# Silu on ScalarE straight from PSUM, and an output projection that accumulates on transposed tokens

**Trace summary.** One profiled execution on the slowest core, in us unless ns is written; L12 is line 12 of the kernel. 1 busy time (PEld: TensorE's weight loads), 2 busy tenths in 40 slices (PEclk: granted clock), 3 DMA queues, 4 the chain that ended last, 5 costly groups with the idle time before them and its releaser, 6 DMA issues.

```text
span 164.5 us, 3024 instructions
## 1 busy us (share of the span) xinstructions
PE 156.2 (95%) x1156; PEld 122.8 (75%) x1156; DVE 94.7 (58%) x176; ACT 48.0 (29%) x105; POOL 54.7 (33%) x129
## 2 busy tenths in 40 slices
PE   5899999999999999999999999999999999999980
PEld 5575876866676896578887787887888888878860
DVE  0424387556797946768437686844868445643242
ACT  0503124431425135115226136124313221032100
POOL 5008801303263504464106325502643105540011
PEclk9999999999999999999999999999999999999997
DMA  5999999900000000000000000000000000000000
GB/s 157 257 246 248 229 339 387 379 20 0 0 2 8 0 0 4 0 8 4 32 0 0 4 32 0 4 32 0 0 32 6 32 0 0 32 4 32 0 32 32
DMA packets 5633, 10.67 MB, mean 65 GB/s; under 512 B 751, under 2 KB 4436, under 8 KB 5364
## 3 DMA queue, kind: packets, MB, share of 16 engines
q1 hardware_dynamic: 5146, 10.07, 20.7%
q10 hardware_dynamic: 474, 0.41, 0.9%
HBM read 9.27 MB, written 1.21 MB: 64 GB/s over the span
## 4 chain that ended last, share of the span: by engine, by line
PE 83%; DVE 6%; DMA 3%; POOL 3%; issue 2%; SPq 0%; ACT 0%; POOLq 0%
PE bank_s L571 19%; PE bank_z L588 19%; PE bank_z L465 5%; PE bank_p L480 3%; PE bank_s L508 3%; DMA x_rows<-in_x 3%; PE bank_s L439 3%; PE bank_w L522 3%; PE bank_s L566 3%; PE bank_p L454 2%; PE bank_p L481 2%; PE bank_o L537 2%; PE bank_w L588 2%; PE bank_o L538 2%; PE bank_w L526 2%; PE bank_z L454 2%
## 5 line engine op out<-in xcount | busy, mean ns | idle before, releaser
L571 PE MATMUL bank_s<-hnT,w 128*128 128x256 f32 (+1 forms) x160 | 35.2, 363 | 0.0
L588 PE MATMUL bank_z<-w,act 128*128 128x256 f32 (+1 forms) x144 | 33.6, 381 | 0.0
L571 PEld LDWEIGHTS bank_s<-hnT,w 128*128 128x128 f32 x160 | 28.9, 190 | 5.0
L588 PEld LDWEIGHTS bank_z<-w,act 128*128 128x128 f32 (+1 forms) x144 | 25.1, 182 | 4.7 <-issue 0.4
L862 DVE SCALAR_TENSOR_TENSOR act<-th,bank_s 128x512 f32<-128x512 f32 (+1 forms) x20 | 13.0, 648 | 20.2 <-ACT th L726 20.1
L355 POOL TENSOR_TENSOR rstd<-var,exponents 128x3 f32<-128x3 f32 (+1 forms) x10 | 8.9, 891 | 42.8 <-DVE var L846 42.8
L726 ACT ACTIVATE th<-bank_s 128x512 f32<-128x512 f32 (+1 forms) x20 | 11.3, 565 | 32.3 <-PE bank_s L571 32.3
L833 DVE RECIPROCAL recip<-bank_w 128x222 f32<-128x222 f32 (+1 forms) x11 | 16.4, 1495 | 1.2 <-PE bank_w L526 1.2
L465 PE MATMUL bank_z<-xT,wT 128*128 128x288 f32 x48 | 12.9, 415 | 0.0
L710 ACT ACTIVATE phi_q<-bank_p 128x222 f32<-128x222 f32 (+1 forms) x11 | 3.9, 351 | 29.7 <-PE bank_p L490 29.7
L720 ACT ACTIVATE probs<-bank_s 111x888 f32<-111x888 f32 (+1 forms) x11 | 9.8, 888 | 9.1 <-PE bank_s L508 9.1
(11 more groups left out here) (113 smaller groups left out, 243.7 us busy)
## 6 DMA issues: line engine op xcount, KB each, us to landing
x_rows<-in_x SPq DMA_DIRECT2D x5, 576.0 KB, 11.5
q<-in_L_ffn_fc_q SPq DMA_DIRECT2D x2, 1024.0 KB, 19.1
s<-in_L_ffn_fc_scales SPq DMA_DIRECT2D x2, 1024.0 KB, 21.3
out<-fin SPq DMA_DIRECT2D x9, 128.0 KB, 1.7
x_rows<-in_x SPq DMA_DIRECT2D x2, 288.0 KB, 4.5
w_rows<-in_L_tok_W SPq DMA_DIRECT2D x2, 256.0 KB, 6.7
w_rows<-in_L_tok_W ACTq DMA_DIRECT2D x1, 256.0 KB, 2.9
wvp<-in_L_attn_Wv SPq DMA_DIRECT2D x1, 256.0 KB, 8.5
```

Source lines behind the costliest of these rows:

```text
L571: last = mm(block[:, i], w1[:, e, f * 128:(f + 1) * 128], hnT[p % 2][:, e, 0:n], start=False, stop=(i == 1 and e == E2 - 1))
L588: last = mm(z_bank(b)[0:w, 0:D], act2[:, f, in_pair(b)], w2[:, f, :], start=(f == 0), stop=(f == FB - 1))
```

**Starting point.**

| what | before |
|---|---|
| time, median of 3 | 166.48 us (166.31 to 167.93) |
| the profiled execution | 166.23 us, span 164.5 us |
| TensorE matmul busy | 156.2 us (95%) |
| VectorE busy | 94.7 us (58%) |
| ScalarE busy | 48.0 us (29%) |
| GpSimd busy | 54.7 us (33%) |
| chain that ended last | TensorE 83%, VectorE 6%, DMA 3%, GpSimd 3% |
| granted TensorE clock, mean | 0.993 |

**Computes.**

```python
h = tokens(x) + pos                                   # [32, 37, 256]
paths = sigmoid(h @ Wp + bp)                          # 8 heads, depth 5
attn = softmax(masked(cumprod(agree(paths)).sum(-1) / 5))
h = layernorm(h + (attn @ (h @ Wv)) @ Wo)
y = (layernorm(h) * ln_gamma + ln_beta) @ w1 + fc1_bias      # 1024 hidden
h = layernorm(h + 0.5 * (silu(y) @ w2 + fc2_bias))
```

**Modification.** fc1_bias is loaded as eight further rows of the vectors that are transposed into per-partition columns. A hidden block is four products alone. ScalarE applies Silu with the bias column, 256 columns at a time, and writes the activations; tanh, the VectorE step and GpSimd's `own_block` are gone. The activation table is exchanged by hand: Silu ahead of the hidden blocks, Exp ahead of the next exponentials. The output projection begins with transposes of hT into its bank, and the products with Wo accumulate on them; its wait for ctxT now stands behind the transposes.

```diff
-        N_VEC = 4 * E2
+        N_VEC = 4 * E2 + FB
+        b1_col = vec_cols[:, 4 * E2:N_VEC]
...
-        BIAS_COLS = 2 * 128 + HD
-        own_block = sb("own_block", [BIAS, FQ, PAIR], BF16)
...
             def attention_out(b):
                 w = width(b)
                 done = (first_token(b) + w - 1) // R + 1
+                if b > 0:
+                    pe.wait_ge(hnT_ready, b)
+                for e in range(E2):
+                    mm(bank_o[0:w, e * 128:(e + 1) * 128], hT[:, e, tokens_of(b)], ident[:], start=(e == 0), stop=False,
+                       is_transpose=True)
                 pe.wait_ge(ctxT_ready, done)
                 if b == 0:
                     pe.wait_ge(wo_in, 16)
-                else:
-                    pe.wait_ge(hnT_ready, b)
-                mm(bank_o[0:w, 0:D], ctxT[:, 0, tokens_of(b)], wo[:, 0, :], start=True, stop=False)
-                mm(bank_o[0:w, 0:D], ctxT[:, 1, tokens_of(b)], wo[:, 1, :], start=False, stop=False)
-                mm(bank_o[0:w, 0:128], hT[:, 0, tokens_of(b)], ident[:], start=False, stop=False)
-                mm(bank_o[0:w, 128:D], hT[:, 1, tokens_of(b)], ident[:], start=False, stop=True).then_inc(attn_psum, 1)
+                mm(bank_o[0:w, 0:D], ctxT[:, 0, tokens_of(b)], wo[:, 0, :], start=False, stop=False)
+                mm(bank_o[0:w, 0:D], ctxT[:, 1, tokens_of(b)], wo[:, 1, :], start=False, stop=True).then_inc(attn_psum, 1)
...
                 block = hidden_block(p, j)
-                mm(block, bias_parts[:, (j // 2) * 128:(j // 2 + 1) * 128],
-                   own_block[:, 2 * (j % 2):2 * (j % 2) + 2, 0:n], start=True, stop=False)
                 for i in range(2):
                     f = 2 * j + i
                     for e in range(E2):
-                        last = mm(block[:, i], w1[:, e, f * 128:(f + 1) * 128], hnT[p % 2][:, e, 0:n], start=False,
-                                  stop=(i == 1 and e == E2 - 1))
+                        last = mm(block[:, i], w1[:, e, f * 128:(f + 1) * 128], hnT[p % 2][:, e, 0:n], start=(e == 0),
+                                  stop=(e == E2 - 1))
...
-            def tanh_of(p, j):
+            def silu_of(p, j):
                 act.wait_ge(y_psum, 4 * p + j + 1)
-                if 4 * p + j > 1:
-                    act.wait_ge(act_ready, 4 * p + j - 1)
-                act.activation(th[j % 2][:, :, 0:pair_width(p)], hidden_block(p, j), ACT.Tanh, scale=0.5).then_inc(th_ready, 1)
+                if p > 0:
+                    act.wait_ge(z_psum, 4 * p)
+                for i in range(2):
+                    f = 2 * j + i
+                    last = act.activation(act2[:, f, 0:pair_width(p)], hidden_block(p, j)[:, i], ACT.Silu,
+                                          bias=b1_col[:, f:f + 1])
+                last.then_inc(act_ready, 1)
...
                 phi_columns(a)
+                if a - 1 in HIDDEN_AT:
+                    act.preload_act_table(ACT.Exp)
                 exponentials(a)
...
                 if a in HIDDEN_AT:
+                    act.preload_act_table(ACT.Silu)
                     for j in range(4):
-                        tanh_of(HIDDEN_AT[a], j)
+                        silu_of(HIDDEN_AT[a], j)
...
-            def silu(p, j):
-                dve.wait_ge(th_ready, 4 * p + j + 1)
-                if p > 0:
-                    dve.wait_ge(z_psum, 4 * p)
-                n = pair_width(p)
-                stt(out=act2[:, 2 * j:2 * j + 2, 0:n], in0=th[j % 2][:, :, 0:n], scalar=1.0, in1=hidden_block(p, j),
-                    op0=ALU.add, op1=ALU.mult).then_inc(act_ready, 1)
...
-                stt(out=res[0:w, :], in0=z_bank(b)[0:w, 0:D], scalar=0.125, in1=carry[b % 4][0:w, :], op0=ALU.mult,
+                stt(out=res[0:w, :], in0=z_bank(b)[0:w, 0:D], scalar=0.25, in1=carry[b % 4][0:w, :], op0=ALU.mult,
```

More of the change, by code:

```diff
@@ L164, in vit_block @@
         BIAS = 32 * PARTS
-        BIAS_COLS = 2 * 128 + HD
[L166 to L170, removed]
-        own_block = sb("own_block", [BIAS, FQ, PAIR], BF16)
+        bias_f = sb("bias_f", [BIAS, HD])
+        bias_rest = sb("bias_rest", [BIAS, HD])
+        bias_mid = sb("bias_mid", [BIAS, HD], BF16)
+        bias_parts = sb("bias_parts", [BIAS, HD], BF16)
         each_token = sb("each_token", [BIAS, R], BF16)
@@ L174, in vit_block @@
         b2_quarter = sb("b2_quarter", [128, D])
-        th = [sb(f"th{i}", [128, 2, PAIR]) for i in range(2)]
         act2 = sb("act2", [128, FB, PAIR])
@@ L206, in vit_block @@
         carry_step, n2T_psum, hnT_ready = sem("carry_step"), sem("n2T_psum"), sem("hnT_ready")
-        y_psum, th_ready, act_ready, z_psum = sem("y_psum"), sem("th_ready"), sem("act_ready"), sem("z_psum")
+        y_psum, act_ready, z_psum = sem("y_psum"), sem("act_ready"), sem("z_psum")
         res_ready, fstats_ready, fmv_ready = sem("res_ready"), sem("fstats_ready"), sem("fmv_ready")
@@ L210, in vit_block @@
         stored = [sem(f"stored{i}") for i in range(2)]
-        N_VEC_IN, N_WVP_IN = 4, 2
+        N_VEC_IN, N_WVP_IN = 5, 2
         N_CONST = 13
@@ L316, in _ @@
             allowed_step.then_inc(bias_step, 1)
-            pool.wait_ge(bias_in, 2 * PARTS * 16)
+            pool.wait_ge(bias_in, PARTS * 16)
             pool.wait_ge(bias_step, 2)
@@ L331, in _ @@
                                      pattern=[[T, IT], [1, T]], channel_multiplier=-1))
[L332 to L339, removed]
             def subset_products(t):
@@ L481, in values_and_signs @@
                 mm(bank_p[0:n, 0:D + HD], hT[:, 1, columns(t)], wvp[:, 1, :], start=False, stop=False)
-                mm(bank_p[0:n, D:D + HD], each_token[:, 0:n], path_bias, start=False, stop=True).then_inc(proj_psum, 1)
+                mm(bank_p[0:n, D:D + HD], each_token[:, 0:n], bias_parts[:], start=False, stop=True).then_inc(proj_psum, 1)
             def turn_phi(t):
@@ L554, in hidden @@
                         pe.wait_ge(dequant, 1)
-                        pe.wait_ge(bias_step, 11)
                         pe.wait_ge(exp_ready, 4)
@@ L668, in _ @@
                 act.dma_start(vec_rows[i * E2:(i + 1) * E2], vec).then_inc(vec_in, 16)
+            act.dma_start(vec_rows[4 * E2:N_VEC], fc1_bias.rearrange("(f p) -> f p", p=128)).then_inc(vec_in, 16)
             act.wait_ge(bias_step, 1)
             for part in range(PARTS):
[L671 to L674, removed]
+                act.dma_start(bias_f[32 * part:32 * part + 1], bp.rearrange("(o n) -> o n", o=1)).then_inc(bias_in, 16)
             act.preload_act_table(ACT.Exp)
@@ L761, in _ @@
             for j in range(4):
-                tanh_of(OUTS // 2 - 1, j)
+                silu_of(OUTS // 2 - 1, j)
         @block.vector
@@ L939, in _ @@
                     measure_residual(SECOND_HALF_AT[a])
-                if a in HIDDEN_AT:
-                    silu(HIDDEN_AT[a], 0)
                 if a in SECOND_HALF_AT:
                     final(SECOND_HALF_AT[a])
-                if a in HIDDEN_AT:
-                    for j in range(1, 4):
-                        silu(HIDDEN_AT[a], j)
                 if a in BOTH_HALVES_AT:
@@ L964, in _ @@
             final(OUTS - 3)
-            for j in range(4):
-                silu(OUTS // 2 - 1, j)
             for b in (OUTS - 2, OUTS - 1):
```

**Effect.** Change in run time: -3.5%.

| what | after |
|---|---|
| time, median of 4 | 161.21 us (160.59 to 161.72) |
| the kernel before, median of 4 with the run beside it | 166.93 us |
| ratio after to before | 0.965, 95% interval 0.958 to 0.972 |
| the profiled execution | 160.73 us, span 159.0 us |

What follows compares the result with a forecast made beforehand. TensorE, busy for 95% of the span, was taken to set the time where the change acts. Terms: 166.48 - 4.4 (bias products) - 1.4 (transposes) + 0.4 (new waits) = 161.1 us, range 159.8 to 163.2 us.

Steps and rivals of the forecast that it cites:

- The bias products: Hidden blocks on TensorE: removing the two-row bias matmul from five pairs of four blocks saves 20 x 0.22 = 4.4 us.
- The transposes of hT: Output blocks on TensorE: two transposes at 0.26 us together replace two 0.22 us products, 0.18 us less each, 1.4 us.
- The count of eight: Output blocks: eight of ten gain from the transposes; two lie where the chain runs over VectorE and GpSimd.
- Silu at about 0.5 us for 256 columns, covered by TensorE: Hidden blocks: two Silu cost ScalarE 1.0 us per block against TensorE's 1.73 us, so activations are ready no later.
- Exchanges covered, three exponentials about 0.5 us late: ScalarE: seven table loads of 1.28 us stay covered; 3.5 us of output products cover the later exponentials.
- The rival time of 169.7 us: All seven table loads, 9.0 us, reach TensorE through late phi columns and exponentials; slower by over 1% had chance 0.03.
- 0.4 us for small new waits: Allowance added to the forecast time for small new waits, 0.4 us, no place named.

**Why the prediction was right.**

The forecast was 161.1 us, and the kernel took 161.21 us. The main cause is plain: the change removes TensorE work from a stretch in which TensorE is hardly ever idle (0.08 us of 103.76 before, 0.05 us of 98.01 after, at a granted clock of 1.00 in both; waits under about 0.15 us hide in this figure, because a record of 0.38 us outlasts the 0.22 us to the next). This stretch runs from the first hidden pair to TensorE's last product, and the change made it 5.75 us shorter. Of these, 4.00 us are the bias products: without them alone, with tanh and VectorE's product kept, the stretch took 99.76 us. The other 1.76 us are the transposes: the changed kernel with the old output projection took 99.77 us in the stretch (163.32 us in all). The two parts add up to the whole, and nothing is left for the work taken off VectorE: those two kernels differ only in that work, and their stretches are equal.

- *The bias products, forecast at 20 x 0.22 = 4.4 us:* right in mechanism, 0.4 us too large. The price was read from a pair of 256 tokens. The first pair has 160, and its four products cost 0.14 us each; and in the last pair 0.09 us went into a longer wait for ScalarE's normalised columns. The sum was 4.00 us. (The forecast calls this a two-row product; its record has 96 rows by 512 columns. The price doesn't hang on that.)
- *The transposes of hT, forecast at 0.18 us for each of eight blocks, 1.4 us:* right in mechanism, 0.3 us too small. The forecast took 0.26 us for two transposes from those of the normalised tokens; the two of hT took 0.22 us, in place of 0.44 us for two products with the identity, so a block's own work falls by 0.22 us. The count of eight held: the two output blocks ahead of the first hidden pair gave nothing, since the way from the patch products to that pair, in which both lie, took 42.77 us before and 42.78 us after. There the chain runs over the dequantisation and the normalisation on VectorE and GpSimd. That 1.76 us is just 8 x 0.22 is partly chance: one block gave only 0.04 us, and shorter waits elsewhere gave that back. With the wait for ctxT put back ahead of the transposes the kernel took 161.39 us and its stretch 98.01 us, as in the changed kernel, so the gain doesn't come from filling a wait.
- *Silu at about 0.5 us for 256 columns, covered by TensorE:* it took 0.47 us, two of them 0.84 us against 1.73 us of products. The Trainium skill (page "ScalarE: Activation LUTs", section "What ACT_TABLE_LOAD costs") gives 280 ns plus 0.833 ns for each column with a bias column, 493 ns here by estimate, and says that neighbours overlap by about 93 ns; the trace has 471 ns and an overlap of 102 ns (2 x 471 - 840).
- *Exchanges covered, three exponentials about 0.5 us late:* they came 0.50 us late, and this reached nothing. With tanh in place of Silu and no exchange the stretch took the same 98.01 us (160.71 us in all). The rival time of 169.7 us, all loads exposed, is refuted by that. The same section of the Trainium skill adds a drain of 1380 ns to a load of 1283 ns, 2.66 us for each switch. The trace agrees on the load and shows no drain on either side of it: ScalarE's activation of phi_k ended at 85.20 us, the load ran from 85.22 to 86.50 us, and the exponential began at 86.52 us.
- *0.4 us for small new waits:* they came, 0.28 us in two places, and they lie in the two measured parts above. TensorE waited 0.19 us for VectorE's phi behind one output block and 0.09 us more for ScalarE in the last pair; about 0.15 us of older waits vanished. Net they cost about 0.1 us.

The mechanism was right; that the number is right to 0.1 us is partly luck. Measured beside each other, the two kernels are 5.7 us apart by the medians (166.93 and 161.21 us) and 5.75 us in the stretch, while a gain of 5.4 us was forecast: one term was 0.4 us too large, one 0.3 us too small, and most of the allowance wasn't used. And the forecast started from 166.48 us, 0.45 us below the median that the result was compared with.

**What to carry to other kernels.**

Where the chain of waits is one engine back to back, price a change by the distance from start to start in that chain, for each shape apart, and multiply: mean durations of overlapping records (382 ns for a bias product that cost 0.22 us) say too much. Work that moves between two engines off the chain was worth nothing here, in either direction: 13 us less on VectorE and 13.6 us more on ScalarE left the stretch unchanged. That holds as long as no step of the chain begins to wait for them. With the shorter output blocks one such wait appeared (0.19 us for VectorE's phi), so a further cut of TensorE's work may pay less than its own length; that was not tried. When single runs scatter by more than the part in question, compare the same stretch of the traces from one fixed event to another: it told 99.76 from 98.01 us while the medians spread over more than 1 us.

**What had not been expected of the hardware.**

- The scatter between the six traced executions sits in their first 15 us. From the group of patch products at 13.37 to 15.27 us to the first hidden pair it took 42.77 to 42.79 us in all six; the pair began at 56.14, 56.33, 56.38, 57.35, 57.72 and 58.06 us. Two traces that should be equal behind it were equal to 0.01 us. In the execution that began it last, TensorE was idle for 1.35 us, waiting for the second half of the first patches, until 7.67 us. Then the granted clock fell to the lower level, 1.2 GHz (0.54 from 8 to 9 us, 0.50 from 9 to 11 us, 0.75 from 11 to 12 us), while TensorE was busy without a gap, and was back at 1.00 from 12 us. The channel product that took 0.97 us in four of the other traces (four records) took 1.44 us there. The clock also goes with the time where no trace was kept: of the changed kernel with the old output projection, the two executions with a mean granted clock of 0.987 and 0.988 took 164.11 and 164.20 us, and the two with 0.996 and 0.993 took 162.54 and 162.18 us. In the two executions that began the pair at 57.35 and 57.72 us the granted clock was 1.00 throughout and the first products were longer all the same (1.22 us for six records, in place of 0.72 us); why stays open. The row of the granted clock, in tenths over 40 slices of the span, from the page of the kernel before without bias products:

```profile
PEclk9959999999999999999999999999999999999999
```

- A transpose of float32 costs half a product with the identity: 128 columns took 0.11 us from start to start instead of 0.22 us. The records show why: the transpose is one record and the product two. The groups of the kernel after and of the kernel before, nine blocks of 128 tokens each (L524 makes both transposes of a block, L539 one of its two products):

```profile
L524 PE MATMUL bank_o<-ident,hT 128*128 128x128 f32 x18 | 3.5, 276 | 0.0
L539 PE MATMUL bank_o<-ident,hT 128*128 128x128 f32 x18 | 3.5, 274 | 0.0
```

  Over the whole kernel TensorE has 1156 records before and 1116 after. The 40 that went are the 20 bias products and two for each of ten output blocks. A record is as long in both forms and stands 0.11 us behind the one ahead of it in both; its load of the data into the array is shorter for the transpose (141 ns against 190 ns), which changed no distance here. The Trainium skill (page "TensorE: Matmul & The Clock Gate", section "Part 4: PE-mode transpose") has about 275 ns for a bfloat16 transpose of 128 x 128 within a kernel. The float32 record of this trace is as long, 276 ns; in a stream of products the price is the distance, 0.11 us.
